# The head and the tail of a channel-wise filtered leaky ReLU on TensorE: channel 0's f made directly, tables on GpSimd, the last image in its own banks

### What is the reference?

```python
lin = einsum('oc,chw->ohw', W, coord) + b[:, None, None]   # coord: x and y from -1 to 1
x = x + sin(lin)[None]                                     # x: (2, 512, 256, 256) float32
out = x + bias[None, :, None, None]
out = _sep_upfirdn(out, up_filter * 2, 2, 1, (6, 5))       # along w, then along h: 512 x 512
out = leaky_relu(out, 0.2) * sqrt(2.0)
out = _sep_upfirdn(out, down_filter, 1, 2, (6, 5))         # back to 256 x 256
```

### Which lines change?

At the head, f of channel 0 (`f0_...`) is computed on VectorE as the sine of the full phase instead of from the tables, and VectorE adds it to x for both images of channel 0. The tables for the other channels move from VectorE to GpSimd, with more operations as GpSimd's forms need them. The load of x for channel 0 is issued from ScalarE's queue, the up band is scaled on ScalarE, nine products into a free bank run before the first real one, `a` of image 1 goes into the banks of `p`, and ScalarE and VectorE each copy half of the first two `a`. The taps of the down band are split behind the first copy of `a`, and its load stands behind the store of the table and the load of f's rows for channel 2. At the tail, `p` of the last image goes tile by tile into the free banks of `y` with two copiers, `o` of the last image into `a`'s banks, and the last channel is stored in three pieces.

```diff
+    WARM_UP = 9
...
-                load_x(0)
...
+                load_x(1)
+                sp.wait_ge(trig_ready, 1)
+                sp.dma_start(trig_dram[:, :, :].rearrange("q c w -> (q c) w"), trig[:, :]).then_inc(trig_saved, 16)
...
+            sp.wait_ge(trig_saved, 16)
+            load_f_rows(2)
             sp.wait_ge(down_taps_placed, 32)
             sp.dma_start(down_band[:, :],
                          down_band_dram[0:P * DNW].rearrange("(r m) -> r m", m=DNW)).then_inc(down_band_loaded, 16)
...
-            store(C - 1)
...
+            sp.wait_ge(last_o_copied[0], 1)
+            sp.dma_start(out[C - 1, 0, :, :].rearrange("(t p) w -> p t w", p=P),
+                         o_out[(C - 1) % 2][:, 0, :, :]).then_inc(last_o_stored[0], 16)
+            sp.wait_ge(last_o_copied[2], 1)
+            sp.dma_start(out[C - 1, 1, P:H, :], o_out[(C - 1) % 2][:, 1, 1, :]).then_inc(last_o_stored[2], 16)
+            sp.wait_ge(o_stored[0], 16 * (C // 2))
+            sp.wait_ge(o_stored[1], 16 * (C // 2 - 1))
+            for i in range(3):
+                sp.wait_ge(last_o_stored[i], 16)
...
+            def reduce(phase, turns, angle, ready):
+                chain(nc.gpsimd.tensor_scalar(turns, phase, 1.0 / (2 * math.pi), ROUND, ALU.mult, ALU.add))
+                chain(nc.gpsimd.tensor_scalar(turns, turns, -ROUND, -TWO_PI_A, ALU.add, ALU.mult))
+                chain(nc.gpsimd.tensor_tensor(angle, turns, phase, ALU.add))
+                chain(nc.gpsimd.tensor_scalar(turns, turns, TWO_PI_B / TWO_PI_A, None, ALU.mult))
+                chain(nc.gpsimd.tensor_tensor(angle, angle, turns, ALU.add))
+                nc.gpsimd.tensor_scalar(angle, angle, -PI_DOWN, PI_DOWN, ALU.max, ALU.min).then_inc(ready, 1)
+            pool.wait_ge(offset_made, 1)
+            pool.wait_ge(coords_scaled, 1)
+            pool.wait_ge(cols_params_loaded, 32)
+            chain(nc.gpsimd.tensor_scalar(phase[:, :], coord[:, :], w_cols[:, 0:1], cols_offset[:, 0:1], ALU.mult, ALU.add))
+            reduce(phase[:, :], turns[:, :], angle[:, :], angle_ready)
+            pool.wait_ge(params_ready, 1)
+            for t in range(HT):
+                last = nc.gpsimd.tensor_scalar(turns_rows[:, 0, t, :], w_wide[:, :, 1], coord_rows[:, t:t + 1], None,
+                                               ALU.mult)
+            chain(last)
+            for t in range(HT):
+                last = nc.gpsimd.tensor_tensor(phase_rows[:, 0, t, :], turns_rows[:, 0, t, :], b_wide, ALU.add)
+            chain(last)
+            chain(nc.gpsimd.tensor_scalar(phase_rows[:, 1, :, :], phase_rows[:, 0, :, :], math.pi / 2, None, ALU.add))
+            reduce(phase_rows[:, :, :, :].rearrange("p q t c -> p (q t c)"),
+                   turns_rows[:, :, :, :].rearrange("p q t c -> p (q t c)"),
+                   angle_rows[:, :, :, :].rearrange("p q t c -> p (q t c)"), angle_rows_ready)
...
+            for m in range(BATCH, IMAGES):
...
+            act.dma_start(x_raw[0][:, :, :, :].rearrange("p n t w -> p (n t) w"),
+                          x[0, :, :, :].rearrange("n (t p) w -> p (n t) w", p=P)).then_inc(x_loaded[0], 16)
+            act.dma_start(down_taps[:, :], down_filter.partition_broadcast(HALF)).then_inc(down_taps_loaded, 16)
             act.wait_ge(zeros_made, 1)
             nc.scalar.activation(table_warm[:, :], zeros[:, 0:1], ACT.Sin)
+            act.wait_ge(up_band_loaded, 32)
+            nc.scalar.activation(up_band[:, :], up_band_raw[:, :], ACT.Copy, scale=2.0).then_inc(up_band_ready, 1)
+            for t in range(HT):
+                act.wait_ge(f0_angle_ready, t + 1)
+                nc.scalar.activation(f0_sin[:, t, :], f0_angle[:, t, :], ACT.Sin).then_inc(f0_sin_ready, 1)
             act.wait_ge(angle_ready, 1)
             nc.scalar.activation(trig[:, :], angle[:, :], ACT.Sin).then_inc(trig_ready, 1)
+            for m in range(2):
+                act.wait_ge(a_made, m + 1)
+                nc.scalar.copy(a_sb[m][:, 0, :], a_bank(m, 0)).then_inc(a_bank_copied, 1)
...
+            copy_last_p(0)
             copy_o(IMAGES - 2)
-            copy_p(IMAGES - 1, 0)
-            copy_p(IMAGES - 1, 1)
-            copy_o(IMAGES - 1)
+            copy_last_p(2)
+            act.wait_ge(last_o_made, 1)
+            nc.scalar.copy(o_out[(C - 1) % 2][:, 1, 0, :], a_ps[:, 0, 0:H]).then_inc(last_o_copied[1], 1)
+            act.wait_ge(last_o_copied[1], 1)
+            act.dma_start(out[C - 1, 1, 0:P, :], o_out[(C - 1) % 2][:, 1, 0, :]).then_inc(last_o_stored[1], 16)
...
             dve.wait_ge(params_spread, 1)
...
+            nc.vector.tensor_copy(params_wide[:, :], p_ps[0][:, 0, :]).then_inc(params_ready, 1)
+            dve.wait_ge(params_ready, 1)
+            nc.vector.tensor_scalar(row_phase[:, :], coord_rows[:, :], w_wide[:, 0, 1:2], b_wide[:, 0:1],
+                                    ALU.mult, ALU.add).then_inc(f0_step, 1)
+            dve.wait_ge(f0_step, 1)
+            for t in range(HT):
+                nc.vector.tensor_scalar(f0_phase[:, t, :], coord[:, :], w_wide[:, 0, 0:1], row_phase[:, t:t + 1],
+                                        ALU.mult, ALU.add).then_inc(f0_step, 1)
+            for t in range(HT):
+                dve.wait_ge(f0_step, 2 + t)
+                nc.vector.tensor_scalar(f0_turns[:, t, :], f0_phase[:, t, :], 1.0 / (2 * math.pi), ROUND,
+                                        ALU.mult, ALU.add).then_inc(f0_step, 1)
...
+            for t in range(HT):
+                dve.wait_ge(f0_step, 10 + t)
+                nc.vector.tensor_scalar(f0_angle[:, t, :], f0_angle[:, t, :], -PI_DOWN, PI_DOWN,
+                                        ALU.max, ALU.min).then_inc(f0_angle_ready, 1)
+            dve.wait_ge(x_loaded[0], 16)
+            for n in range(BATCH):
+                for t in range(HT):
+                    if n == 0:
+                        dve.wait_ge(f0_sin_ready, t + 1)
+                    last = nc.vector.scalar_tensor_tensor(x_sum[n][:, t, :], f0_sin[:, t, :], bias_wide[:, 0:1],
+                                                          x_raw[0][:, n, t, :], ALU.add, ALU.add)
+                last.then_inc(x_summed, 1)
...
+            for m in range(2):
+                dve.wait_ge(a_made, m + 1)
+                nc.vector.tensor_copy(a_sb[m][:, 1, :], a_bank(m, 1)).then_inc(a_copied, 1)
+                if m == 0:
+                    dve.wait_ge(down_taps_loaded, 16)
+                    nc.vector.tensor_copy(down_taps_split[:, :, :],
+                                          down_taps[:, :].rearrange("p (j o) -> p o j", o=2)).then_inc(down_taps_ready, 1)
             dve.wait_ge(trig_rows_ready, 1)
-            for c in range(2):
-                f_first(c)
-                f_second(c)
-            copy_a(0)
+            f_first(1)
+            f_second(1)
             for m in range(IMAGES):
                 c, n = divmod(m, BATCH)
-                if m + 1 < IMAGES:
+                if 0 < m < IMAGES - 1:
...
+            copy_last_p(1)
+            copy_last_p(3)
+            dve.wait_ge(last_o_made, 2)
+            dve.wait_ge(o_stored[(C - 1) % 2], 16 * ((C - 1) // 2))
+            nc.vector.tensor_copy(o_out[(C - 1) % 2][:, 1, 1, :], a_ps[:, 1, 0:H]).then_inc(last_o_copied[2], 1)
...
+            for _ in range(WARM_UP):
+                nc.tensor.matmul(p_ps[1][:, 0, :], pick[:, 0, :], pick[:, :, :].rearrange("p c m -> p (c m)"),
+                                 start=True, stop=True, skip_group_check=True)
             pe.wait_ge(up_band_ready, 1)
             up_rows_first(0, False)
             up_rows_second(0)
-            step(0)
+            up_rows_first(1, False)
+            up_rows_second(1)
+            pe.wait_ge(a_copied, 1)
+            pe.wait_ge(a_bank_copied, 1)
+            pe.wait_ge(trig_ready, 1)
+            for q in range(2):
+                rows = slice(q * HALF, q * HALF + HALF)
+                last = nc.tensor.matmul(a_ps[:, q, 0:WID], pick[rows, 1, :], trig[rows, :],
+                                        start=True, stop=True, skip_group_check=True)
+                if q == 0:
+                    last.then_inc(a_copied, -1)
+            last.then_inc(rows_spread, 1)
+            up_cols(0)
+            pe.wait_ge(a_bank_copied, 2)
...
+            for tile in range(2):
+                down_product(y_ps[:, tile:tile + 1, 0:H], (tile,), z[1]).then_inc(last_p_made, 1)
             down_cols(IMAGES - 2)
-            down_rows(IMAGES - 1)
-            down_cols(IMAGES - 1)
+            for tile in range(2, UT):
+                down_product(y_ps[:, tile:tile + 1, 0:H], (tile,), z[1]).then_inc(last_p_made, 1)
+            for k, (lo, hi, start) in enumerate(DN_SPAN):
+                pe.wait_ge(last_p_copied[k % 2], k // 2 + 1)
+                for t in range(HT):
+                    for half in range(2):
+                        col = t * P + half * HALF
+                        last = nc.tensor.matmul(a_ps[half * HALF:(half + 1) * HALF, t, lo:hi],
```

(92 more changed lines are left out.)

17 lines of the change are left out of this document (4 added, 13 removed).

### What does the profiler show before the change?

How to read it: one execution, slowest core, us unless ns; L and a number is a source line. 1 busy time by engine, 2 the same in 40 slices (tenths; PEclk the granted TensorE clock), 3 DMA queues, 4 the chain that set the end, 5 groups by cost and what they waited for, 6 DMA issues and landing times.

```text
span 827.1 us, 42472 instructions; the slowest of 8 cores (818.8 to 827.1 us)
## 1 busy us (share of the span) xinstructions
PE 796.3 (96%) x18442; PEld 761.6 (92%) x18442; DVE 544.6 (66%) x661; ACT 475.7 (58%) x644; POOL 165.5 (20%) x140
## 2 busy tenths in 40 slices
PE   2889999999999999999999999999999999999996
PEld 1778999999999999999999999999999999999996
DVE  5555766766767767667667667676676676776762
ACT  1354656656656556565566565565665665655654
POOL 2111122122122122122122112112212212212210
PEclk9999999999999999999999999999999999999999
DMA  3544645655654655644755654655545655644612
GB/s 67 102 80 90 101 118 99 102 119 98 101 119 101 101 118 105 106 109 113 102 104 110 108 101 111 106 101 113 103 102 114 103 102 116 104 104 111 98 40 64
DMA packets 85648, 84.12 MB, mean 102 GB/s; under 512 B 3877, under 2 KB 85606, under 8 KB 85606
## 3 DMA queue, kind: packets, MB, share of 16 engines
q1 hardware_dynamic: 85520, 83.69, 52.4%
q10 hardware_dynamic: 86, 0.00, 0.0%
HBM read 49.92 MB, written 33.76 MB: 101 GB/s over the span
## 4 chain that ended last, share of the span: by engine, by line
PE 94%; issue 2%; ACT 1%; DMA 1%; DVE 1%; SPq 0%; POOL 0%; ACTq 0%; DVEq 0%; POOLq 0%
PE p_ps L463 48%; PE y_ps L410 29%; PE a_ps L410 17%; ACT z L276 1%; DMA up_band_dram<-in_up_filter_dram 1%; DVE z L377 0%; DMA up_band_raw<-up_band_dram 0%; ACT o_out L289 0%; DMA up_band_dram<-zeros 0%; POOL x_sum L252 0%; DVE a_sb L371 0%; ACT p_rows L282 0%; SPq L183 0%; DVE f_part L353 0%; DVE f_sb L362 0%
## 5 line engine op out<-in xcount | busy, mean ns | idle before, releaser
L276 ACT ACTIVATE z<-y_ps 128x1024 f32<-128x1024 f32 x256 | 248.4, 1022 | 207.0 <-PE y_ps L410 207.0
L371 DVE COPY a_sb<-a_ps 128x1024 f32<-128x1024 f32 x128 | 156.8, 1225 | 260.9 <-PE a_ps L410 260.9
L377 DVE SCALAR_TENSOR_TENSOR z<-y_ps,z 128x1024 f32<-128x1024 f32 x256 | 300.3, 1215 | 2.6 <-ACT z L276 2.6
L463 PE MATMUL p_ps<-down_band,z 128*64 128x67 f32 (+1 forms) x8192 | 286.8, 224 | 5.9 <-issue 5.3
L252 POOL TENSOR_TENSOR x_sum<-x_raw,f_sb 128x512 f32<-128x512 f32 x128 | 163.3, 1276 | 629.6 <-DVE f_sb L362 592.8
L463 PEld LDWEIGHTS p_ps<-down_band,z 128*64 128x64 f32 x8192 | 269.6, 137 | 12.3 <-issue 6.7
L410 PE MATMUL y_ps<-up_band,a_sb 64*128 64x133 f32 (+1 forms) x4096 | 261.0, 277 | 2.3 <-DVE z L377 1.2
L410 PEld LDWEIGHTS y_ps<-up_band,a_sb 64*128 64x128 f32 x4096 | 249.7, 188 | 3.4 <-issue 3.1
L282 ACT COPY p_rows<-p_ps 128x512 f32<-128x512 f32 x256 | 150.2, 587 | 118.8 <-PE p_ps L463 118.4
L410 PE MATMUL a_ps<-up_band,x_sum 64*128 64x138 f32 (+1 forms) x2048 | 176.7, 291 | 10.2 <-POOL x_sum L252 7.1
L410 PEld LDWEIGHTS a_ps<-up_band,x_sum 64*128 64x128 f32 x2048 | 140.7, 188 | 20.4 <-issue 11.7
(11 more groups left out here) (32 smaller groups left out, 12.9 us busy)
## 6 DMA issues: line engine op xcount, KB each, us to landing
x_raw<-in_x_dram SPq DMA_DIRECT2D x64, 512.0 KB, 5.4
out_dram<-o_out SPq DMA_DIRECT2D x64, 512.0 KB, 3.6
f_rows<-trig_dram SPq DMA_DIRECT2D x62, 256.0 KB, 8.6
trig_dram<-trig SPq DMA_DIRECT2D x1, 128.0 KB, 5.0
up_band_raw<-up_band_dram SPq DMA_DIRECT2D x2, 34.5 KB, 2.4
down_band_dram<-zeros SPq DMA_DIRECT2D x1, 36.0 KB, 2.7
down_band<-down_band_dram SPq DMA_DIRECT2D x1, 36.0 KB, 2.3
up_band_dram<-zeros SPq DMA_DIRECT2D x1, 35.0 KB, 2.3
```

The source lines that it names most:

```text
L276: nc.scalar.activation(z[m % 2][:, 2 * i:2 * i + 2, :], y_ps[:, 2 * i:2 * i + 2, :], ACT.Relu, scale=GAIN * (1.0 - SLOPE)).then_inc(relu_m ...
L371: nc.vector.tensor_copy(a_sb[m % 2][:, :, :], a_ps[:, :, :]).then_inc(a_copied, 1)
L377: nc.vector.scalar_tensor_tensor(banks, y_ps[:, 2 * i:2 * i + 2, :], GAIN * SLOPE, banks, ALU.mult, ALU.add).then_inc(z_made[i], 1)
L463: last = nc.tensor.matmul(bank[half * HALF:(half + 1) * HALF, j, lo:hi], data[:, k, col:col + HALF], down_band[:, start:start + hi - lo], ...
```

### How long did it take before?

| | us |
|---|---|
| time, median of 3 runs | 830.26 (827.85 to 832.68) |
| profiled execution, its own time | 828.67 |
| its span, slowest core (the eight: 818.8 to 827.1) | 827.1 |
| PE busy | 796.3 (96%) |
| DVE, ACT, POOL busy | 544.6, 475.7, 165.5 |

### What happened to the run time?

Change in run time: -0.48%.

The median of 19 runs is 826.81 us (822.21 to 828.13) against 830.26 us before; the ratio of the two is 0.9952 with a 95% interval of 0.9938 to 0.9967, a gain of 4.0 us (2.7 to 5.1); the two medians alone differ by 3.5 us. That is 0.2 us inside the upper end of the forecast's range and 4 us above its likeliest time. The forecast gave 0.83 to a gain of over 0.5%; the measured one is 0.48% (0.33 to 0.62). The profiled execution took 822.85 us, with a span of 821.1 us on its slowest core (815.5 to 821.1 over the eight). It is one of the shorter executions, so its trace looks better against the one before (827.1 us) than the medians do.

The account below looks back on a forecast made before the run. The prediction took TensorE to set the time, with its loop untouched, so only head and tail count: 830.3 us less 5.0 us for the head and 2.7 us for the tail gives 822.6 us, range 818.5 to 827.0 us.

Parts of the forecast that it names:

- a gain of over 0.5%: Whole kernel: faster by over 0.5% with 0.83, within 0.5% with 0.14, slower by over 0.5% with 0.03.
- the head's term: Head: step(1) starts at 21 to 22 us instead of 26.64, taking about 5.0 us off the time.
- TensorE sets the time and the loop is untouched: Whole kernel: TensorE holds 94% of the chain of waits; only its entry into the loop and the end after it count.
- The first product 3.5 to 5 us earlier, since the up band lands sooner: Head: first product near 11.5 to 13 us instead of 16.47; x's load no longer stands ahead of the taps.
- Step(1) at 21 to 22 us: Head: step(1) starts at 21 to 22 us, about 5 us earlier than 26.64.
- three limits: Head: step(1) is held by GpSimd's table operations, x_sum of image 2, and the down band behind f's rows.
- The other limits of step(1): Head: besides the down band, GpSimd's table operations and x_sum of image 2 (2.49 us for two before).
- the chain on GpSimd: Head: GpSimd's table operations, named among what holds step(1), whose start was put at 21 to 22 us.
- The tail, 2.7 us: Tail: 1.76 us from two idle gaps closing, about 0.2 us from a smaller final copy, 0.8 from a smaller store.
- The way to the other side: Head: GpSimd's chain and late down band hold step(1) until about 31 us, losing 4.5 us; time near 832; no chance given.

### Why was the prediction right in size only at the tail?

The main cause of the outcome: the new tail gives 3.1 us of the 4.0 us (ratio 0.9963, interval 0.9949 to 0.9977, with the tail alone), and the new head 0.5 us, which cannot be told from nothing (ratio 0.9994, 0.9981 to 1.0007, with the head alone). The forecast of 822.6 us summed 2.7 us from the tail and 5.0 us from the head; the measured 826.8 us lies 4 us above it because the head's term failed. The time came to lie within the range of 818.5 to 827.0 us by 0.2 us, and that is luck as far as the head goes: its steps did not happen as forecast. The gain of over 0.5% that was given 0.83 was just missed, with 0.48%.

- **TensorE sets the time and the loop is untouched.** The first half holds, 94% of the chain of waits before and after. The second was used as if the steps behind step(1) cost the same in both kernels, and in the traces they do not. From step(1) to the last `up_cols` it was 781.0 us before and 777.3 us after, on average over the eight cores, and 777.3 us with the new head alone. TensorE's idle time that no semaphore explains ("issue", at fixed places of its code between 26 and 66 us, where it runs its loop for the first time) was 4.1 us before and 0.9 us after. This term was missing in the sum. How much of it belongs to the change is not settled: the kernel with the new tail and the old head had 2.6 us, and each figure is from one execution.
- **The first product 3.5 to 5 us earlier, since the up band lands sooner.** It missed: over the eight cores the first product came 1.0 us earlier, at 15.1 instead of 16.1 us. The up band was scaled at 12.2 to 14.2 us, against 11.7 to 12.9 us before. With x of channel 0 issued from ScalarE's queue, it stands ahead of the zeros of the band: their transfer took 4.5 to 5.3 us instead of 2.3 to 3.2 us, while the taps took 2.2 to 2.6 us instead of 3.5 to 4.7 us. The wait only moved. This is read from the durations; no run moved the load of x back. The Trainium skill, "DMA: Bandwidth & Descriptors", section "Issuing engines are not separate DMA queues", says that transfers issued from different engines share the same sixteen DMA engines and interleave; these durations agree.
- **Step(1) at 21 to 22 us.** This is the step of the prediction that cost the gain. It named the late down band, now behind the load of f's rows, as one of three limits and priced it at nothing beyond the others. Measured, step(1) began at 25.6 to 30.2 us, 28.0 on average against 26.7 before. On core 7 the down band was issued at 21.55 us, as its taps are split only behind the first copy of `a`, and landed 7.62 us later behind f's rows; the load of the rows, issued at 20.38 us, took 7.8 us itself. With these two loads swapped and nothing else, the band landed in 1.6 to 3.7 us, step(1) began at 24.8 us on average, and the kernel took 823.2 us, 2.2 us (with an uncertainty of some 1.9) under the changed one. That the queued load holds step(1) is shown by this; the size of what it costs is only just clear of the noise.
- **Where the wait stands.** The first product that reads the down band came 4.3 to 5.7 us after the start of step(1), on core 7 at 35.06 us, while the program waits for the band ahead of the whole step. On core 7 x_sum of image 2 was complete near 25.2 us; had step(1) begun then, its first product on the down band would by these distances have come near 30 us, about when the band landed. That is an estimate; a wait moved behind the products that do not need the band was not tried.
- **The other limits of step(1).** The prediction named the chain on GpSimd and gave it no price. Its operations took 0.40 to 1.13 us each, the angles ended at 18.6 us on core 7, and their sine waited on ScalarE behind the second copy of `a` until 21.14 us, so that x_sum of image 2 began at 23.92 us. Even with the down band there in time 21 to 22 us was out of reach: with the loads swapped the earliest core began at 23.0 us, the mean at 24.8 us.
- **A wait of TensorE costs more than its length.** Behind the 6.3 us of idle time, step(1)'s first `up_cols` took 3.85 us for 32 instructions that take 2.01 us in the loop at the higher level. The sum had no term for this.
- **The tail, 2.7 us.** The mechanism is right and the sum a little low: measured alone the tail gave 3.1 us, and in the traces 3.6 us. The two gaps of 0.88 us closed as said, and the last copies took 0.37 and 0.42 us instead of 0.59 us. The last stores landed 1.8 and 1.9 us after their issue instead of 3.4 us, where 0.8 us had been put down for the smaller store.
- **The way to the other side** was step(1) at 31 us and a time near 832 us. Its mechanism, the late down band, is the one that acted, and single cores came within a microsecond of that start (30.2 us). The smaller idle time on issue and the tail outweighed it.

Why executions of one kernel lie between 822 and 828 us is not shown by a trace of a long one. Their records give a hint: in the shortest (822.21 us) the slowest core had a span of 820.5 us at a mean granted clock of 0.991, in the longest (828.13 us) 826.4 us at 0.988. In the kernel with the load of the down band moved ahead of f's rows the traced execution was the longest of six, and one of its cores, with 825.3 us and 0.988, had idled 5.6 us on issue in two gaps and run at half clock behind each. The time is that of the slowest of eight cores, so one core with such a gap can decide it. The averages fit: with the new head alone the average core gained 1.4 us and the slowest 0.5 us.

What stays open: why the idle time on issue is smaller in the changed kernel than before. Holding back x moved it to another block of code and raised it to 3.2 us. Leaving out the nine idle products, which is eighteen instructions fewer ahead of the loop and the same transfers, raised it to 2.6 us. So both the transfers and the places of the blocks in the code seem to bear on it, and one execution each does not separate them from chance.

### What carries over to other kernels?

Before reordering the transfers of a prologue, list for each what waits for it and when it lands behind what now stands ahead of it: a band of 36 KB behind 256 KB of rows landed after 7.6 us instead of 1.8 us and used up what the rest of the prologue had won. List also where the wait stands: here it stood 4 to 6 us ahead of the first product that needs the band. The stretch behind an earlier start belongs into the sum as well: with step(1) at 24.8 us instead of 28.0 us, TensorE's idle time on issue was 2.6 us instead of 0.9 us. A tail has nothing behind it that can take a gain back: closing idle gaps there and shrinking the last copy and store was worth a little more than the rows said.

### What did the runs show of the hardware?

- TensorE's idle time on issue sits at a few fixed places of its instruction stream in the first 66 us, much the same from core to core. In the products of `down_rows` the groups behind the gaps mostly hold 20, 40 and 61 instructions in the kernel before, 15 and 35 in the changed one, and 17, 37 and 58 in the changed one without the idle products. The 35 became 17, and the nine products left out are eighteen instructions: the places move with the number of instructions ahead of them.
- With the load of the down band ahead of f's rows, core 4 waited 1.84 us, ran five instructions, waited 2.33 us, and then ran 6 us at a granted clock of 0.50; core 5 did the same with 2.50 and 1.78 us. Core 3 waited 2.65 us once and kept the higher level (eight instructions in 0.73 us). Two waits with a few instructions between them were followed by the lower level here, a single one of 2.65 us was not.
- On GpSimd, over the eight cores of the changed kernel, an operation of 128x256 elements that multiplies and adds took 0.40 to 0.63 us, the one that limits to a range 1.07 to 1.13 us, and the addition of two tiles 0.72 to 0.92 us. VectorE took 0.29 us for such a limit in the kernel before.
